# Key bias seeded in PSUM, and two elementwise steps moved from GpSimd to ScalarE, in a conditioned attention and adapter kernel

### What is the reference?

```python
def modulated_linear(x, s, aff_w, aff_b, w, b):
    style = s @ aff_w.T + aff_b
    w_mod = w[None, :, :] * style[:, None, :]
    demod = jax.lax.rsqrt(jnp.sum(w_mod * w_mod, axis=2) + EPS)
    w_mod = w_mod * demod[:, :, None]
    return jnp.einsum('bni,boi->bno', x, w_mod) + b
...
kx = modulated_linear(x, s, k_aff_w, k_aff_b, k_w, k_b)
kx = kx.reshape(B, N, H, D)
q = k = v = kx
scores = jnp.einsum('bnhd,bnjd->bnhj', q, k) / math.sqrt(D)
A = jax.nn.softmax(scores, axis=-1)
out = jnp.einsum('bnhj,bnjd->bnhd', A, v).reshape(B, N, F)
x = x + modulated_linear(out, s, o_aff_w, o_aff_b, o_w, o_b)
...
dg = conditions @ down_gamma      # db, ug, ub likewise
w_down = down_project[None, :, :] * dg[:, None, :] + db[:, None, :]
act = jax.nn.relu(jnp.einsum('bsd,bdh->bsh', x, w_down))
w_up = up_project[None, :, :] * ug[:, None, :] + ub[:, None, :]
x = x + (jnp.einsum('bsh,bhd->bsd', act, w_up) + x)
```

### What was edited?

ScalarE writes the broadcast key bias over both banks of ps_proj (seed_bias), and the projection's matmuls add to it with start=False. TensorE transposes the identity into these banks once at the start (set_written_bits). VectorE's addition and the tile kx are gone; keyT and val are transposed from PSUM. output_weights and residual_input move from GpSimd's program into ScalarE's: each is now made in iteration e for element e, between the two halves of spread_keys(e + 1). SyncE's program and its waits are unchanged. The declarations of kx and of the semaphores are left out of the diff here.

```diff
@@ TensorE
+            def set_written_bits():
+
+                for b in range(NB):
+                    for t in range(4):
+                        last = nc.tensor.matmul(ps_proj[:, b, t * P:(t + 1) * P], ident[:, :], ident[:, :],
+                                                is_transpose=True, start=(t == 0), stop=(t == 3), skip_group_check=True)
+                last.then_inc(bits_set, 1)
...
                 pe.wait_ge(wk_ready, after(e, 1, 1))
-                if e >= 1:
-                    pe.wait_ge(kx_ready, after(e - 1, 2, b + 1))
+                pe.wait_ge(bias_ready, after(e, 1, 1))
...
-                                                w_k[e % 2][:, k, :], start=(k == 0), stop=(k == KC - 1))
+                                                w_k[e % 2][:, k, :], start=False, stop=(k == KC - 1), skip_group_check=True)
...
+            set_written_bits()
             demodulation_sums(0)
@@ ScalarE
+            def seed_bias(e):
+
+                if e >= 1:
+                    act.wait_ge(val_ready, after(e - 1, 2, 2))
+                    act.wait_ge(keyT_ready, after(e - 1, 2, 2))
+                else:
+                    act.wait_ge(k_bias_in, 16)
+                    act.wait_ge(bits_set, 1)
+                nc.scalar.activation(ps_proj[:, :, :].rearrange("p b (u f) -> p (b u) f", u=NU),
+                                     k_bias[:, :].unsqueeze(1).to_broadcast([P, TILES, F]), ACT.Copy).then_inc(bias_ready, 1)
...
+            def output_weights(e):
+
+                if e == 0:
+                    act.wait_ge(style_ready, 2)
+                if e >= 2:
+                    act.wait_ge(oproj_mm, after(e - 2, 2, 2))
+                for k in range(KC):
+                    last = nc.scalar.activation(w_o[e % 2][:, k, :], wT[:, 1, k, :], ACT.Copy, scale=style[:, 1, k, e:e + 1])
+                last.then_inc(wo_ready, 1)
+
+            def residual_input(e):
+
+                act.wait_ge(x_in[e % 2], dma_done(e, 2))
+                if e >= 2:
+                    act.wait_ge(x1_ready, after(e - 2, 2, 2))
+                for m in range(KC):
+                    last = nc.scalar.activation(xb[e % 2][:, m, :], xT[e % 2][:, m, :], ACT.Identity, bias=o_bias[:, m:m + 1])
+                last.then_inc(xb_ready, 1)
...
+            seed_bias(0)
             demodulation_root(0)
             demodulation_root(1)
...
             spread_keys(0, 1)
+            seed_bias(1)
             for e in range(B + 1):
...
                 if e + 1 < B:
                     spread_keys(e + 1, 0)
+                if e < B:
+                    output_weights(e)
+                    residual_input(e)
                 if e >= 1:
                     hidden(e - 1)
                 if e + 1 < B:
                     spread_keys(e + 1, 1)
                 if e < B:
                     evacuate_attT(e)
+                if e + 2 < B:
+                    seed_bias(e + 2)
@@ GpSimd
-            residual_input(0)
-            output_weights(0)
             for e in range(B):
                 adapter_weights(e)
                 if e + 1 < B:
-                    residual_input(e + 1)
-                    output_weights(e + 1)
                     place_queries(e + 1, 0)
                     place_queries(e + 1, 1)
@@ VectorE
                 dve.wait_ge(proj_mm, after(e, 2, b + 1))
-                nc.vector.tensor_tensor(kx[:, b].rearrange("p u h d -> p u (h d)"),
-                                        ps_proj[:, b, :].rearrange("p (u f) -> p u f", u=NU),
-                                        k_bias[:, :].unsqueeze(1).to_broadcast([P, NU, F]), ALU.add).then_inc(kx_ready, 1)
-                dve.wait_ge(kx_ready, after(e, 2, b + 1))
...
-                                    kx[:, b].rearrange("p u h d -> p h u d")).then_inc(keyT_ready, 1)
+                                    ps_proj[:, b, :].rearrange("p (u h d) -> p h u d", u=NU, h=H)).then_inc(keyT_ready, 1)
...
-                                        kx[:, :, u].rearrange("p b j d -> p d b j")).then_inc(val_ready, 1)
+                                        ps_proj[:, :, u * F:(u + 1) * F].rearrange("p b (j d) -> p d b j", d=D)).then_inc(val_ready, 1)
```

More of the change, by code:

```diff
@@ L92, in build @@
         out_sb = [sb(f"out_sb{i}", NT, KC, TOK) for i in range(2)]
-        kx = sb("kx", NB, NU, H, D)
         keyT = sb("keyT", NB, NR, H)
@@ L133, in build @@
         style_mm = sem("style_mm")
+        bits_set = sem("bits_set")
         cond_mm = sem("cond_mm")
@@ L150, in build @@
         adapter_ready = sem("adapter_ready")
-        kx_ready = sem("kx_ready")
+        bias_ready = sem("bias_ready")
         proj_mm = sem("proj_mm")
@@ L518, in adapter_weights @@
                                         ALU.add).then_inc(adapter_ready, 1)
[L520 to L538, removed]
             def place_queries(e, b):
@@ L687, in _ @@
             dve.wait_ge(wk_in, 16)
-            dve.wait_ge(k_bias_in, 16)
             key_weights(0)
```

### Where does the old version spend its time?

One profiled execution on the slowest core, in us unless ns is written; L12 is line 12 of the kernel. 1 busy time (PEld: TensorE's weight loads), 2 busy tenths in 40 slices (PEclk: granted clock), 3 DMA queues, 4 the chain that ended last, 5 costly groups with the idle time before them and its releaser, 6 DMA issues.

```text
span 176.5 us, 5836 instructions
## 1 busy us (share of the span) xinstructions
PE 141.2 (80%) x2534; PEld 99.9 (57%) x2534; DVE 138.3 (78%) x191; ACT 87.0 (49%) x146; POOL 101.2 (57%) x105
## 2 busy tenths in 40 slices
PE   0899276974998699969969899869797998688960
PEld 0897165854475558645756567546665685445630
DVE  0244746599498999999979999999799999977332
ACT  3321866248156646654654565356626663842300
POOL 8800999739088647955693649473938294800000
PEclk9999967898899999999999999999999999999998
DMA  5910098004700069008700591059104300440113
GB/s 172 352 42 0 13 279 241 30 4 88 254 4 6 2 143 292 36 4 216 247 2 4 121 315 32 4 134 295 37 4 106 136 6 0 93 149 4 58 65 119
DMA packets 6906, 18.10 MB, mean 103 GB/s; under 512 B 1113, under 2 KB 1241, under 8 KB 6881
## 3 DMA queue, kind: packets, MB, share of 16 engines
q1 hardware_dynamic: 6448, 16.69, 32.1%
q10 hardware_dynamic: 432, 1.05, 1.7%
HBM read 9.31 MB, written 4.22 MB: 77 GB/s over the span
## 4 chain that ended last, share of the span: by engine, by line
PE 41%; DVE 26%; issue 13%; ACT 8%; POOL 8%; DMA 2%; DVEq 0%; POOLq 0%
PE ps_att L348 10%; PE ps_proj L283 10%; POOL key_q L546 6%; DVE att_n L660 5%; ACT key_k L456 5%; PE ps_att L325 5%; PE ps_scores L309 4%; PE ps_scores L298 4%; DVE keyT L607 3%; DVE kx L599 3%; DVE row_max L622 3%; DVE out_sb L682 2%; DVE val L615 2%; DMA style_sb<-in_style 2%; PE ps_adapter L375 2%
## 5 line engine op out<-in xcount | busy, mean ns | idle before, releaser
L456 ACT ACTIVATE key_k<-keyT 32x512 f32<-32x512 f32 x64 | 40.2, 627 | 26.7 <-DVE keyT L607 26.2
L546 POOL TENSOR_TENSOR key_q<-keyT,bit_mask 128x512 f32<-128x512 f32 x32 | 34.3, 1096 | 28.0 <-DVE keyT L607 23.3
L537 POOL TENSOR_SCALAR xb<-xT,adapter_sb 128x512 f32<-128x512 f32 x16 | 24.9, 1567 | 23.5 <-DVE x1T L673 23.5
L283 PE MATMUL ps_proj<-w_k,xT 128*128 128x256 f32 x128 | 33.9, 413 | 0.0
L298 PE MATMUL ps_scores<-key_k,key_q 128*32 128x64 f32 x1024 | 19.5, 233 | 14.7 <-POOL key_q L546 10.9
L348 PE MATMUL ps_att<-attT,w_o 128*128 128x512 f32 x64 | 30.5, 620 | 0.2
L283 PEld LDWEIGHTS ps_proj<-w_k,xT 128*128 128x128 f32 x128 | 25.4, 208 | 4.0
L298 PEld LDWEIGHTS ps_scores<-key_k,key_q 128*32 128x32 f32 x1024 | 17.0, 118 | 18.3 <-POOL key_q L546 15.2
L444 ACT ACTIVATE probsT<-ps_scores,bit_mask 128x512 f32<-128x512 f32 x32 | 19.4, 688 | 9.2 <-PE ps_scores L309 9.2
L325 PE MATMUL ps_att<-val_k,probsT 128*32 128x64 f32 x1024 | 16.8, 220 | 4.5 <-issue 3.5
L348 PEld LDWEIGHTS ps_att<-attT,w_o 128*128 128x128 f32 x64 | 12.0, 198 | 13.5 <-issue 13.3
(11 more groups left out here) (56 smaller groups left out, 162.2 us busy)
## 6 DMA issues: line engine op xcount, KB each, us to landing
xT<-in_x SPq DMA_DIRECT2D x8, 512.0 KB, 5.4
val_k<-val SPq DMA_DIRECT2D x32, 128.0 KB, 2.4
out<-out_sb SPq DMA_DIRECT2D x16, 256.0 KB, 2.5
row_bc<-batch_rows SPq DMA_DIRECT2D x8, 448.0 KB, 5.0
adapter_sb<-in_adapter ACTq DMA_DIRECT2D x1, 513.0 KB, 8.5
wT<-in_wT ACTq DMA_DIRECT2D x2, 256.0 KB, 4.6
style_sb<-in_style SPq DMA_DIRECT2D x1, 262.0 KB, 3.5
k_bias<-in_k_b SPq DMA_DIRECT2D x1, 128.0 KB, 6.9
```

The costliest lines, as they stand in the source:

```text
L283: last = nc.tensor.matmul(ps_proj[:, b, u * F:(u + 1) * F], xT[e % 2][:, k, t * P:(t + 1) * P], w_k[e % 2][:, k, :], start=(k == 0), stop= ...
L456: last = nc.scalar.activation(key_k[part, b, :, a, :], keyT[part, b], ACT.Copy)
L537: last = nc.gpsimd.tensor_scalar(xb[e % 2][:, m, :], xT[e % 2][:, m, :], o_bias[:, m:m + 1], None, ALU.add)
L546: last = nc.gpsimd.tensor_tensor(key_q[:, b, :, u, :], keyT[:, b], bit_mask[:, u:u + 1].unsqueeze(2).to_broadcast([P, NR, H]), ALU.mult)
```

### What were the times without the change?

| | before |
|---|---|
| profiled execution: time, span | 178.27 us, 176.5 us |
| mean granted TensorE clock | 0.968 of full speed |
| TensorE matmul busy | 141.2 us, 80% |
| VectorE busy | 138.3 us, 78% |
| ScalarE busy | 87.0 us, 49% |
| GpSimd busy | 101.2 us, 57% |
| chain that ended last: TensorE, VectorE, issue, ScalarE, GpSimd | 41%, 26%, 13%, 8%, 8% |
| GpSimd xb (L537), w_o (L528) busy | 24.9 us in 16, 14.6 us in 16 |
| VectorE transposes keyT (L607), val (L615), from SBUF | 1055 ns, 1041 ns each |
| VectorE transpose att (L648), from PSUM | 680 ns each |
| load of k_bias, issue to landing | 6.9 us |

### Faster or slower?

The changed kernel took 201.04 us, the median of four runs (197.91 to 203.92), against 178.78 us for the kernel before. Two of the four, 202.29 and 203.92 us, are slow runs, with a lower granted clock (0.911 and 0.894, against 0.926 and 0.920), and the ratio of 1.11, 95% interval 1.10 to 1.13, is taken from the other two: slower by about 20 us. The profiled execution took 197.91 us with a span of 196.1 us, 19.6 us more than before. The forecast was 190 us, between 182 and 196; all four runs lie above that range.

The account below looks back on a forecast made before the run. The prediction took a loop through late xb and the rows' load to bound the kernel at 20.4 us an iteration; with start, first wait and end the terms gave +13, rounded to +11 us: 190 us, range 182 to 196.

Parts of the forecast that it names:

- the loop: Late xb(e) holds SyncE's x load and the rows behind it, which w_k(e+2) needs; 20.4 us an iteration, 2.2 more.
- the moved work: On ScalarE: the seed about 1.1 us in idle time, xb 1.26 us, w_o about 0.8 us.
- the 1.8 us for the key bias: At the start ScalarE holds the root behind the seed, which needs the key bias: about 1.8 us more.
- The sum: All terms added, from start, first wait, five periods and last iterations: +13 us over the kernel before.
- the first wait: The first w_k to wait for its rows costs about 2.6 us more.
- The five periods: The loop binds from w_k(2) to w_k(7), so five periods cost 11 us.
- The last iterations: At the end, with no loads left, the iterations give back about 2 us.
- the rounding: The total of +13 us was rounded down to +11 because landings might be shorter.
- row_max to the end of keyT: Loop term from row_max to the end of the first keyT: 8.1 us, less 0.7 for kx, 7.4.
- end of xb to w_k: Loop term for issue and landing of the rows on SyncE's queue: about 6 us.
- w_k and out_sb to row_max: Loop term on VectorE from w_k and out_sb up to the next row_max: 2.4 us.
- the shorter path: Rival: rows land before w_k, no loop binds, chain without kx saves 1 us an iteration: 170 us; faster 0.08.

### Why the direction was right and the size too small

**The main cause.** The changed kernel lost its 20 us because xb moved by one iteration, not because it moved to another engine. SyncE's load of x for element e + 2 waits for xb(e), and the load of the rows for e + 2 stands behind it on the same queue. With xb(e) made in iteration e, the rows leave late, and w_k(e + 2) needs them in the same iteration. That closes a loop: softmax, transposes, projection, keyT, key_k, w_o, xb, load, w_k, softmax. With only the two loads swapped on SyncE, the rows ahead of x, the changed kernel took 172.6 us in place of 201.0. With the same ScalarE work done for the next element it took 170.9 us. And the kernel before, with its w_o and xb made late but still on GpSimd, took 219.4 us in place of 178.4; there the second key_q came late as well, so not all of these 41 us are the loop's.

**Right: the loop, and where it closes.** The prediction named the wait for xb, the rows behind it, the six w_k that wait, and ScalarE's w_o and xb in between. Its terms for the moved work measured close: w_o 0.91 us (about 0.8 was given), xb 1.32 (1.26), the seed 1.03 (1.1). At the start the root of the demodulation came at 9.68 us in place of 7.88, so the 1.8 us for the key bias held. The sum gave the first wait 2.6 us: w_k(2) started at 45.90 us, and at 42.5 to 43.6 in the three kernels with the seed in which it did not wait. Up to there the sum said 4.4 us more than before, and 4.85 were measured.

**Where the 8.6 us between 11 and 19.6 went.** Six w_k wait for their rows, w_k(2) to w_k(7), one in each iteration, with five periods between them. The forecast added 11 us, and the profiled execution was 19.6 us longer than before. Up to the first w_k that waits the sum was 0.4 us short. The five periods cost 13.7 us where 11 were given. The last iterations cost 1.1 us where 2 were to come back. And the terms added up to 13.4, of which the rounding took 2.4 away.

**Wrong: the last iterations were to give back 2 us.** From w_k(7) to the end took 44.3 us, against 43.2 before. This step is off by 3.1 us, the largest single miss. More than half of it is a saving that came in no kernel: with the two loads swapped the same stretch took 43.0 us, with w_o and xb made one iteration ahead 43.0, and with both back on GpSimd 42.8. In the chain of waits after, against the chain with the loads swapped:

```profile
157.23 1.97 PE ps_scores L316 x8
159.19 2.36 PE ps_proj L290 x8
...
179.06 1.81 issue
```

```profile
133.75 1.00 PE ps_scores L316 x8
134.75 1.74 PE ps_proj L290 x8
...
153.98 1.54 issue
```

The lines called issue are time in which TensorE stood still in the middle of the last attention matmuls, with no releaser that the profile shows; the kernel before has no such stop there. All five kernels with the seed have it, 1.2 to 1.8 us long. Its cause is open. The changed kernel alone also ran the transposes and the projection behind its last wait at a lower clock, which took 4.33 us against 2.74. These are readings of the traces and were not tested.

**Too small: the period.** For one turn of the loop the prediction added up 20.4 us, and 21.18 were measured in the mean. Its terms, one by one:

| | given | measured in the five turns |
|---|---|---|
| row_max to the end of keyT | 7.4 | 7.3 in three, 8.9 and 9.2; mean 8.0 |
| key_k | 2.55 | 2.6 |
| w_o and xb | 2.1 | 2.15 |
| end of xb to w_k | 6 | 5.3, 7.6, 7.2, 7.6, 5.3; mean 6.6 |
| w_k and out_sb to row_max | 2.4 | 0.9 in the first (no out_sb yet), 2.1 in the others; mean 1.8 |

Two terms were too small by 0.6 us each, and one was too large by as much. The 6 us for the rows were the time to landing alone; SyncE's issues of x and of the rows ahead of it take another 0.5, and the landing varied from 4.76 to 7.09, in the mean 6.1. The other small term took TensorE at full clock throughout. Four turns of the timeline after, transposes and, in two, the first half of the projection:

```profile
69.57 1.09 PE L316 MATMUL ps_scores<-ident,probs 128*128 128x128 f32 x8 [3.15 <-ACT probs L455]
...
91.27 1.09 PE L316 MATMUL ps_scores<-ident,probs 128*128 128x128 f32 x8 [1.53 <-ACT probs L455]
...
92.19 1.89 PE L290 MATMUL ps_proj<-w_k,xT 128*128 128x256 f32 x8
...
112.59 1.97 PE L316 MATMUL ps_scores<-ident,probs 128*128 128x128 f32 x8 [4.35 <-ACT probs L455]
...
114.35 2.68 PE L290 MATMUL ps_proj<-w_k,xT 128*128 128x256 f32 x8
...
157.23 1.97 PE L316 MATMUL ps_scores<-ident,probs 128*128 128x128 f32 x8 [3.11 <-ACT probs L455]
```

In the first three turns of the loop the granted clock over these matmuls was 1.00, and the transposes took 1.09 us; in the two that follow and behind the last wait it was 0.62, 0.58 and 0.64, with 1.97 us at the lower of the two clock levels. In the chain this adds 1.6 and 1.9 us to two of the five turns, 0.7 a period in the mean. That the waits bring the lower clock is argued, not tested: from w_k(3) to w_k(7) the mean granted clock was 0.92 in the changed kernel and 1.00 in the kernel with the two loads swapped, which has no such wait. The idle time directly ahead does not tell the turns apart, as 3.15 us of it stood ahead of transposes of 1.09 us and 3.11 ahead of transposes of 1.97. The Trainium skill, page "TensorE: Matmul & The Clock Gate", section "Part 1: The HAM clock gate", has two levels, 1.2 GHz when idle and 2.4 GHz when busy; the trace agrees nearly, with 1.97 to 1.09 us, a ratio of 1.8.

**Wrong: the rounding.** The terms added up to 13.4 us, and the forecast took 11, on the ground that the loads might land sooner, and its range ended at 196. In the loop the rows landed in 6.1 us in the mean and in up to 7.1, no sooner than the 6 of the sum, so nothing supported that. The unrounded sum, with no gain at the end and 0.7 us a period for the lower clock, would have been 4.4 + 5 x (20.4 + 0.7 - 18.44) = 17.7, and 19.6 was measured.

**Right, and hidden: the shorter path.** The prediction said that the loss of kx would save about 1 us an iteration if nothing else bound, and that the kernel would then take 170 us. With the wait gone, by the swap of the loads or by w_o and xb made one iteration ahead, the period was 16.9 us against 18.4, 1.5 us less, and the kernels took 171 to 173 us. With w_o and xb back on GpSimd it was 17.1. So nearly all of the saving belongs to the seed and the loss of kx, and at most 0.2 us to the move off GpSimd, although VectorE's att_n took 1028 ns with them on GpSimd, 732 to 751 without, and 1209 before. Why the saving is 1.3 to 1.5 us and not 1 was not looked into.

### What carries over to other kernels?

When work moves between engines, write down for which element it is now made and who waits for it: a buffer release that had an iteration of slack can turn into the loop that sets the period. On a queue that issues in order, put the load that is needed first and waits for least in front; here that swap alone is worth 28 us. And when a sum finds a new loop, count the issue of each transfer beside its landing, allow for a slower TensorE behind the waits, and do not round the sum down.

### What did the runs show of the hardware?

Eight transposes of TensorE took 1.09 us where the granted clock was 1.00 and 1.97 us where it was 0.58 to 0.64, in turns of one kernel, behind 0.8 to 3.2 and behind 3.1 to 5.5 us of idle time. A 448 KB load of one row to all partitions, issued 0.4 us behind a load of 512 KB, took 4.8 to 7.1 us to land. A VectorE transpose of 128x512 with a strided output took the same from PSUM as from SBUF: 1059 and 1055 ns for keyT, 1021 and 1041 for val. VectorE's w_k took 675 ns before, beside GpSimd's work, and 482 in the changed kernel, when it came alone behind its wait; GpSimd's w_o took 1.83 us for two, and 2.79 beside att_n.
